# TensorE adds up the queries' products of a gated delta rule from a ring in SBUF, and the routing stands at the second block's end

### Which function is being tuned?

```python
xn = layernorm(x)
# s: the recurrent branch
q, k, v = (silu(causal_conv4(xn @ W) + b) for W, b in ...)     # q, k scaled to length 1 per head
alpha, beta = sigmoid(xn @ Wa + ba), sigmoid(xn @ Wb + bb)
def step(S, t):                                               # S: 16 x 16 for each of 8 * 16 heads
    err = v[t] - einsum('bij,bi->bj', S, k[t])
    S = alpha[t] * S + beta[t] * k[t][:, :, None] * err[:, None, :]
    o[t] = einsum('bij,bi->bj', S, q[t])
s = (rmsnorm(o) * rms_w * sigmoid(silu(xn @ Wgd) @ Wgu)) @ Wo
# the experts
gates = softmax(xn @ gate_w); the two largest of 8, scaled to sum 1
y = sum over the two of weight * (gelu(layernorm(xn @ w1[e] + b1[e])) @ w2[e] + b2[e])
out = x + s * silu(layernorm(y + xn))
```

### What does the change do?

Everything that bears on the queries moves from VectorE's reduction to TensorE. `q_prod` writes its products with the summed index `i` outermost, (i, j, c), into one of two halves of `prod_q`, each for four chunks. For a group of four chunks TensorE adds 16 slices of 256 columns in PSUM with the identity as weights (f32), and VectorE copies the 256 sums out (`q_take`), two groups later. `q_sum` is gone. TensorE's groups stand at fixed places of its program: after units of the first stage, after halves of experts, before the last stage, and after row tiles of the last stage. `finish` collects its own products in `acc` and adds the queries' sums at its end. The queries' factors `qg` are laid out (n, i, c). Buffers are shared in other ways to make room, `x_ps` has half its size (a transpose waits for the one before it to be read), and SyncE's loads and stores of blocks stand elsewhere. The routing stands after block 1's `finish`.

```diff
-MID = 21
+QG = 4
+NQ = NCH // QG
+Q_UNITS = {47: 1, 51: 2, 60: 3, 64: 4, 68: 5, 72: 6, 81: 7, 85: 8, 114: 9, 121: 10, 125: 11, 129: 12, 136: 13, 142: 14, 146: 15,
+     150: 16}
+Q_SCATTER = 23
+Q_HALVES = {1: 24, 13: 25, 15: 26, 17: 27, 19: 28, 21: 29, 23: 30, 25: 31, 27: 32, 38: 33, 40: 34, 42: 35, 44: 36, 46: 37, 48: 38,
+     50: 39, 52: 40, 64: 41, 66: 42, 68: 43, 70: 44, 72: 45, 74: 46, 76: 47}
+Q_NORM = 58
+Q_LAST = {3: 59, 8: 60, 12: 61, 17: 62, 22: 63, 27: 64}
...
-        qg = sb("qg", [P, NCH, CH, DH])
+        qg = sb("qg", [P, NCH, DH, CH])
...
+            def queries(upto):
+                while nq[0] < upto:
+                    q = nq[0]
+                    src = prod_q[:, q % 2, :].rearrange("p (k i x) -> p k i x", k=QG, i=DH)
+                    pe.wait_ge(s["pq_full"], QG * (q + 1))
+                    if q > 0:
+                        pe.wait_ge(s["q_free"], q)
+                    for i in range(DH):
+                        last = nc.tensor.matmul(q_ps[:, 0:QG * DH * CH].rearrange("p (k x) -> p k x", k=QG), ident[:, :], src[:, :, i, :], start=i == 0, stop=i == DH - 1)
+                    last.then_inc(s["q_full"], 1)
+                    nq[0] = q + 1
...
                 for w in range(UNITS):
                     unit(tau, w)
+                    queries(Q_UNITS.get(tau * UNITS + w, 0))
...
+            queries(Q_SCATTER)
+            for j in range(KC):
+                rows_in(0, j)
             hidden(0)
             for u in range(2 * TILES):
...
                 expert_out(u)
+                queries(Q_HALVES.get(u, 0))
...
+            queries(Q_NORM)
             for n in range(NG):
...
                 last.then_inc(s["s_full"], 1)
+                queries(Q_LAST.get(n, 0))
...
-            def q_prod(n):
-                chain_done(max(at_s[0], at_s[1], at_q[1]))
-                at_q[0] = step(V.tensor_tensor(pq, bc_mid(state, CH),
-                                               qg[:, n, :, :].rearrange("p (o c) i -> p o c i", o=1).broadcast_to([P, DH, CH, DH]), ALU.mult))
-
-            def q_sum(n):
-                chain_done(max(at_q[0], at_o[0], at_o[1]))
-                at_q[1] = step(V.tensor_reduce(oj[:, n, :, :], pq, AX, ALU.add))
+            def q_prod(tau, n):
+                c = tau * NCH + n
+                g, k = c // QG, c % QG
+                chain_done(max(at_s[0], at_s[1]))
+                dst = prod_q[:, g % 2, k * CSQ:(k + 1) * CSQ].rearrange("p (i j c) -> p i j c", i=DH, j=DH)
+                V.tensor_tensor(dst, last_of(state.rearrange("p j i -> p i j"), CH),
+                                qg[:, n, :, :].rearrange("p i (o c) -> p i o c", o=1).broadcast_to([P, DH, DH, CH]),
+                                ALU.mult).then_inc(s["pq_full"], 1)
+                at_q[0] = c + 1
+
+            def q_take(tau, m):
+                dve.wait_ge(s["q_full"], tau * NQ + m + 1)
+                V.tensor_copy(oj[:, m * QG:(m + 1) * QG, :, :].rearrange("p n j c -> p (n j c)"),
+                              q_ps[:, 0:QG * DH * CH]).then_inc(s["q_free"], 1)
...
             def chunk(tau, n):
+                if n % QG == 0 and n >= 2 * QG:
+                    chain_done(at_o[1])
+                    q_take(tau, n // QG - 2)
...
+                q_take(tau, NQ - 1)
+                dve.wait_ge(s["q_free"], (tau + 1) * NQ)
+                pre_done(pre(V.tensor_tensor(oj, oj, acc, ALU.add)))
...
-                    if tau == 1 and n == MID:
-                        dve.wait_ge(s["lg_free"], NB)
-                        dve.wait_ge(s["tables_done"], 1)
-                        for hf in range(4):
-                            gating(hf)
-                        dispatch()
                 finish(tau)
+                if tau == 1:
+                    dve.wait_ge(s["lg_free"], NB)
+                    dve.wait_ge(s["tables_done"], 1)
+                    for hf in range(4):
+                        gating(hf)
+                    dispatch()
```

More of the change, by code:

```diff
@@ L115, in bass_delta_moe @@
         w_mean = sb("w_mean", [P, E * KC])
-        x_in = sb("x_in", [P, RING, D])
-        xn_row = sb("xn_row", [P, RING, D])
+        row_flat = sb("row_flat", [P, RING * 2 * XW])
+        x_in = row_flat[:, 0:RING * D].rearrange("p (r d) -> p r d", r=RING)
+        xn_row = row_flat[:, RING * D:2 * RING * D].rearrange("p (r d) -> p r d", r=RING)
+        rowpair = row_flat[:, :].rearrange("p (r a w) -> p r a w", r=RING, a=2)
         xhl = sb("xhl", [P, RING, 2 * D], F16)
-        junk = sb("junk", [P, 2, HID], F16)
+        junk = sb("junk", [P, D], F16)
+        junk_e = xhl[:, 0:2, :]
         stat = sb("stat", [P, RING, 6])
-        rowpair = sb("rowpair", [P, RING, 2, XW])
+        zeros = sb("zeros", [P, XW])
         xT_flat = sb("xT", [P, 2 * 2 * KC * B * (HALO + TB)], F16)
@@ L133, in bass_delta_moe @@
         logits = sb("logits", [P, NG, E])
-        og = sb("og", [P, KC, B * TB])
-        og_parts = og[:, :, :].rearrange("p k c -> p (k c)").rearrange("p (n c) -> p n c", n=4)
+        o_out = sb("o_out", [P, DH, TB])
+        prod_q = sb("prod_q", [P, 2, QG * CH * DH * DH])
+        q_flat = prod_q[:, :, :].rearrange("p h x -> p (h x)")
+        og_parts = q_flat[:, 0:4 * HT].rearrange("p (n c) -> p n c", n=4)
+        og = wp_flat[:, 2 * KC * B * TB:4 * KC * B * TB].bitcast(F32).rearrange("p (k c) -> p k c", k=KC)
         shifted = og_parts[:, 0, :].rearrange("p (g e) -> p g e", e=E)
@@ L160, in bass_delta_moe @@
         wu = sb("wu", [P, NCH, CH, 2 * DH])
-        qg = sb("qg", [P, NCH, CH, DH])
-        work = sb("work", [P, 2 * DH * TB + 3 * CH * DH * DH])
+        qg = sb("qg", [P, NCH, DH, CH])
+        work = sb("work", [P, 2 * DH * TB + CH * DH * DH])
         kg = work[:, 0:DH * TB].rearrange("p (n i c) -> p n i c", n=NCH, i=DH)
@@ L167, in bass_delta_moe @@
         prod_w = tmp[:, 0:CSQ]
-        prod_q = tmp[:, CSQ:2 * CSQ]
-        outer = tmp[:, 2 * CSQ:3 * CSQ]
+        outer = prod_w
         oj = kg
-        o_out = sb("o_out", [P, DH, TB])
         norm2 = sb("norm2", [P, 2, TB])
@@ L204, in bass_delta_moe @@
         act_sb = passing[:, 2 * HID:2 * HID + 2 * MC * 2 * P].rearrange("p (a m t) -> p a m t", a=2, m=MC)
-        y_sb = sb("y_sb", [P, 2, 2, D])
+        y_sb = row_flat[:, 0:4 * D].rearrange("p (u c d) -> p u c d", u=2, c=2)
         fstat = sb("fstat", [P, RING, 6])
-        s_sb = y_sb[:, 0, :, :]
+        s_sb = xT_flat[:, 0:4 * D].bitcast(F32).rearrange("p (a d) -> p a d", a=2)
         oT_v = wp_flat[:, 0:2 * KC * B * TB].bitcast(F32).rearrange("p (g b t) -> p g b t", g=KC, b=B)
-        x_ps = ps("x_ps", [P, 2, 2, HT], F16)
+        x_ps = ps("x_ps", [P, 2, HT], F16)
         h_ps = ps("h_ps", [P, 2, HT])
@@ L215, in bass_delta_moe @@
         y_ps = ps("y_ps", [P, 2, D])
+        q_ps = ps("q_ps", [P, HT])
         d_ps = ps("d_ps", [P, HT])
@@ L222, in unit_ps @@
             return h_ps[:, i, :] if i < 2 else t_ps[:, 2 * (i - 2):2 * (i - 1), :].rearrange("p a b -> p (a b)")
-        xtr_ps = x_ps[:, :, 0, :].rearrange("p r (h k t) -> p r h k t", h=2, k=KC)
+        xtr_ps = x_ps[:, 0, :].rearrange("p (h k t) -> p h k t", h=2, k=KC)
         so_ps = (y_ps[:, 0, :], h_ps[:, 0, 0:D])
@@ L231, in bass_delta_moe @@
         u_full u_free gd_ready stage_out0 stage_out1 stage_out2 stage_out3
-        heads_in heads_free prepared chain o_ready o_out
+        heads_in heads_free prepared chain pq_full q_full q_free o_ready o_out
         gmax gexp dgate sel_ready pre_full ddisp pos_ready et_ready
@@ L248, in bass_delta_moe @@
         xe_in_s, w1_e_s, w2_e_s, y_out_s = ring("xe_in", 2), ring("w1_e", 2), ring("w2_e", 2), ring("y_out", 2)
-        N_CONST = 10 + len(CONSTS)
+        N_CONST = 10
         N_IN = 9
@@ L260, in bass_delta_moe @@
         wqkv_raw = kq_flat[:, TAPS * 3 * D:(TAPS + KC) * 3 * D].rearrange("p (k c) -> p k c", k=KC)
[L261 to L266, removed]
+        wtap = q_flat[:, 0:3 * D]
+        wgd_raw = q_flat[:, 3 * D:3 * D + KC * P].rearrange("p (k c) -> p k c", k=KC)
+        wab_raw = q_flat[:, 3 * D + KC * P:3 * D + KC * P + KC * 2 * H].rearrange("p (k c) -> p k c", k=KC)
+        brow32 = q_flat[0:E, 1100:1100 + HID + D]
+        brow16 = q_flat[0:E, 2048:2048 + HID + D].bitcast(F16).rearrange("p (h c) -> p h c", h=2)
         w1_raw = o_out[:, :, :].rearrange("p j t -> p (j t)").rearrange("p (s h) -> p s h", s=4)
-        w1_ctr = og_parts[:, 3, :]
+        w1_ctr = q_flat[:, 3072:3072 + HID]
         w1_parts = work[:, 0:2 * KC * HID].bitcast(F16).rearrange("p (s h k c) -> p s h k c", s=2, h=2, k=KC)
-        wtap_v = qg[:, :, :, :].rearrange("p n c i -> p (n c i)")[:, 0:3 * D]
-        zeros = pair_flat[:, 0:MC * XW].rearrange("p (c w) -> p c w", c=MC)
+        wtap_v = qg[:, :, :, :].rearrange("p n i c -> p (n i c)")[:, 0:3 * D]
         def f_in(g):
@@ L393, in _ @@
                         if k0 < TILES:
```

(116 more changed lines are left out.)

4 lines of the change are left out of this document (removed).

### What did one profiled run look like?

One profiled execution on the slowest core, in us unless ns is written; L12 is line 12 of the kernel. 1 busy time (PEld: TensorE's weight loads), 2 busy tenths in 40 slices (PEclk: granted clock), 3 DMA queues, 4 the chain that ended last, 5 costly groups with the idle time before them and its releaser, 6 DMA issues.

```text
span 3053.5 us, 26638 instructions
## 1 busy us (share of the span) xinstructions
PE 1426.0 (47%) x7334; PEld 784.3 (26%) x7334; DVE 2915.4 (95%) x4511; ACT 1028.6 (34%) x2541; POOL 1118.9 (37%) x1262
## 2 busy tenths in 40 slices
PE   3979999990000399799988990000003220010001
PEld 1434444440000255455555550000002210000000
DVE  7199999999999999999999999999999999999995
ACT  4445555520000266466655664234430000000000
POOL 5141112200588411511133118998878640020002
PEclk9999999995555699899999995555555565555555
DMA  7459433230344443234332334334543560020001
GB/s 185 159 172 284 139 100 97 92 119 25 95 139 129 147 151 107 92 101 168 111 101 94 112 133 91 58 69 97 124 95 102 164 198 0 12 70 0 0 0 55
DMA packets 305597, 319.68 MB, mean 105 GB/s; under 512 B 33908, under 2 KB 282520, under 8 KB 301224
## 3 DMA queue, kind: packets, MB, share of 16 engines
q1 hardware_dynamic: 280872, 284.35, 30.0%
q0 software_dynamic: 24576, 33.64, 5.4%
HBM read 179.26 MB, written 138.63 MB: 104 GB/s over the span
## 4 chain that ended last, share of the span: by engine, by line
DVE 95%; PE 2%; DMA 1%; issue 1%; POOL 0%; SPq 0%; ACT 0%; POOLq 0%; DVEq 0%
DVE work L1363 11%; DVE work L1349 10%; DVE d_ps L1354 10%; DVE delta L1368 10%; DVE work L1377 10%; DVE work L1382 9%; DVE d_ps L1372 5%; DVE wu L1317 2%; DVE work L1313 2%; DVE work L1358 2%; DVE work L1421 2%; DVE work L1420 2%; DVE work L1288 2%; DVE work L1225 1%; DVE wu L1248 1%; DVE wu L1254 1%
## 5 line engine op out<-in xcount | busy, mean ns | idle before, releaser
L692 PE MATMUL y_ps<-wo_sb,og 128*128 128x256 f32 x128 | 46.9, 503 | 1123.9 <-POOL og L1077 1118.3
L1363 DVE TENSOR_TENSOR work<-work 128x512 f32<-128x512 f32 x512 | 366.5, 716 | 0.6
L1349 DVE TENSOR_TENSOR work<-d_ps,wu 128x512 f32<-128x512 f32 x512 | 351.4, 686 | 0.3
L1354 DVE TENSOR_REDUCE d_ps<-work 128x32 f32<-128x512 f32 x512 | 351.2, 686 | 0.3
L1368 DVE TENSOR_REDUCE delta<-work 128x128 f32<-128x512 f32 x512 | 346.0, 676 | 0.0
L692 PEld LDWEIGHTS y_ps<-wo_sb,og 128*128 128x128 f32 x128 | 31.5, 258 | 1134.8 <-POOL og L1077 657.0
L1377 DVE TENSOR_TENSOR work<-d_ps,qg 128x1024 f32<-128x1024 f32 x256 | 311.8, 1218 | 0.0
L669 PE MATMUL y_ps<-wp,passing 128*128 128x256 f32 x1248 | 311.0, 392 | 0.6 <-ACT passing L830 0.6
L1382 DVE TENSOR_REDUCE work<-work 128x64 f32<-128x1024 f32 x256 | 309.5, 1209 | 0.3
L1026 POOL TENSOR_SCALAR svar<-ssq 128x1 f32<-128x1 f32 x156 | 79.4, 509 | 588.8 <-ACT junk L813 587.6
L1077 POOL TENSOR_TENSOR og<-og,wp 128x1024 f32<-128x1024 f32 x16 | 48.5, 3048 | 586.4 <-DMA wp<-o_scratch 586.4
(11 more groups left out here) (233 smaller groups left out, 3636.8 us busy)
## 6 DMA issues: line engine op xcount, KB each, us to landing
qkv_scratch<-passing SPq DMA_DIRECT2D x96, 256.0 KB, 2.5
kqv<-qkv_scratch SPq DMA_DIRECT2D x24, 1024.0 KB, 9.2
xs_scratch<-rowpair SPq DMA_DIRECT2D x39, 514.0 KB, 4.6
xT<-xs_scratch SPq DMA_DIRECT2D x39, 514.0 KB, 5.0
wp<-w_scratch SPq DMA_DIRECT2D x39, 512.0 KB
wp<-in_w SPq DMA_DIRECT2D x39, 512.0 KB
ys_scratch<-y_sb SPq DMA_DIRECT2D x78, 256.0 KB, 2.6
x_in<-in_x SPq DMA_DIRECT2D x128, 128.0 KB, 2.5
```

The lines of the kernel that those rows point to most:

```text
L1349: at_w[h] = step(V.tensor_tensor(pw[h], bc_mid(st[h], CH), wu[:, n, :, 0:DH].rearrange("p (o c) i -> p o c i", o=1).broadcast_to(CJI), ALU ...
L1354: at_v[h] = step(V.tensor_reduce(vh[h], pw[h], AX, ALU.add))
L1363: at_o[h] = step(V.tensor_tensor(po[h], kg[:, n, :, :].rearrange("p (o i) c -> p o i c", o=1).broadcast_to(JIC), bc_mid(uj[:, n, h * HJ:(h ...
```

### What were the times without the change?

| what | value |
|---|---|
| median of three runs | 3058.27 us (3055.48 to 3065.88) |
| the profiled execution's own time | 3055.24 us, span 3053.5 us |
| VectorE busy | 2915.4 us, 95% of the span |
| TensorE busy | 1426.0 us (47%), weight loads 784.3 us |
| GpSimd busy | 1118.9 us (37%) |
| ScalarE busy | 1028.6 us (34%) |
| chain of work that ended last, VectorE's share | 95% |
| VectorE's waits | 52.7 us for the first heads, 16.1 and 11.6 us in the setup, 3.3 us in the routing |

### Faster or slower?

Slower: a run takes 2.5% more time than it did.

The changed kernel takes 3134.48 us (median; 3131.17 to 3142.58) where the kernel before takes 3058.53: 1.0249 times as long, with a 95% interval of 1.0221 to 1.0277. VectorE has lost the work that it was meant to lose, and the kernel is slower all the same.

A forecast was written before the change was run, and what follows sets the result against it. VectorE bounded the old kernel; afterwards TensorE's path would set the end: selection near 810, experts from 1085 to 1975–2050, norms' 465 us to about 2500, last stage's 317 to 2825 us. Range 2765 to 2880.

The forecast's parts named there:

- VectorE loses the reduction and gets small copies back: VectorE, per block: the 309.5 us reduction goes, 64 copies of about 0.3 us, some 20 us, come back.
- A block of VectorE takes 309 us: VectorE, middle block: about 35 us less, counting a little overlap of neighbouring instructions, so 344 us becomes about 309.
- The selection comes some 40 us later than before, near 810 us: TensorE, routing at block 1's end: the selection it waited for at 772 us comes near 810.
- The experts start near 1085: TensorE holds the experts until group 23, chunk 28 of block 2, is multiplied, near 1085 us.
- 24 groups of sums add 4 us each to the experts: TensorE, experts: 24 groups of 16 quarter-microsecond matmuls add about 95 us to about 795, ending near 1975 to 2050.
- The norms take the 465 us that they took: After the experts: norms, bound by GpSimd, take the 465 us TensorE stood idle, ending about 2500.
- The last stage takes 317 us and ends some 130 us after VectorE: Kernel's end: 39.6 us a block, 317 for eight, ending near 2825; VectorE done some 130 us earlier.
- The way to slower that was named: Experts: each of 24 groups costs 12 us more in mutual TensorE and VectorE waits; end near 3110; slower 0.04.

### Why was the prediction wrong?

**The main cause is the halved transpose buffer, to which the prediction gave no price.** The change made room for the queries' sums in PSUM, the memory that TensorE writes into, by giving `x_ps` one bank instead of two, so that each group of transposes of the first stage waits until ScalarE has copied out the one before it. In the trace that is a gap of 4.2 us ahead of 30 of the 56 groups, 152 us over the first stage, and slower units of 24 matmuls behind the gaps (6.9 to 8.1 us in the stretch that was read, where 5.4 were). TensorE falls behind, and VectorE, which has become faster, waits for TensorE: 193 us in the first two blocks. With the second buffer given back and all else as changed the kernel took 2931.6 us instead of 3134.5; the same wait put alone into the kernel before made it 3251.8 instead of 3062.6. Both show it: about 200 us either way, and without it the change is a gain of 4.2%.

Point by point:

- *VectorE loses the reduction and gets small copies back.* Right. Its busy time fell by 295.7 us (2915.4 to 2619.7). The reduction's 309.5 went, 64 copies of 418 ns came (26.7 us; predicted 20), and the queries' factors, laid out the other way, are quicker to write (30.0 us to 18.3).
- *A block of VectorE takes 309 us.* Right where VectorE is let alone: with the second buffer given back and an eighth of the adding a middle block took 309.00 us, 306.29 of them busy. In the kernel as changed, blocks took 313 to 341 behind the routing and over 380 ahead of it, because of waits.
- *The selection comes some 40 us later than before, near 810 us, because the routing now stands at the block's end.* This is the step that failed. It took TensorE's first stage as it was, with 85 us idle between its end and the selection, and put both things that the change adds to this stage at nothing: the wait of the single buffer and 16 groups of sums. The stage ended near 1005 us instead of 687, and the selection came at 1037. With the second buffer given back the stage ended at 801 us: of the 318 us the buffer takes 204, and the remaining 114 are the groups (16 times 7.07 us). The wait put alone into the kernel before, without any groups, moved the stage's end to 938 us. The groups alone did little harm, since most of their time fell into the 85 us: the selection then came at 833, after 23 us of VectorE's waits for sums.
- *The experts start near 1085.* They started at 1322; with two buffers at 1117, 32 us later than said.
- *24 groups of sums add 4 us each to the experts.* Mis-sized: 7.07 us each. The row of the kernel before that was read for it (an expert's output) shows 8 matmul records in 1.99 us, but a matmul in f32 leaves two records (2048 for 64 groups of 16), so these were four matmuls. The halved `x_ps` costs here too: 68 us of waits for ScalarE's copies, while another wait for ScalarE shrank from 43.8 to 8.1. 170 + 68 - 36 = 202 us, and the experts did grow from 796 to 1000 us (first transpose to last output matmul). With an eighth of the adding the kernel with two buffers took 75 us less, not 24 times 6 us: TensorE then waited 56 us among the experts for VectorE, at a lower granted clock (0.93 against 0.97).
- *The norms take the 465 us that they took.* They took 507, and 510 with two buffers. GpSimd's gathers there rose from 1768 ns to 2020 in the mean; why, no run shows.
- *The last stage takes 317 us and ends some 130 us after VectorE.* Right: 312 us from its first matmul to the span's end, and VectorE's last instruction 121 us ahead of that end.

So the new order of things was seen rightly, that the chain of experts, norms and last stage and no longer VectorE sets the end, and it was given a wrong start. Even with the buffer put right the time, 2931.6, lies above the range that was given (2765 to 2880): the experts started 32 us late and ended at 2114 us where 1975 to 2050 was said, by the price of a group of sums above all, and the norms took 45 us more. The way to slower that was named, waits of the experts for VectorE and of VectorE for the sums, was not the one that came: TensorE waited for none of VectorE's products among the experts, and behind the routing VectorE waited 61 us for sums in all. That the 3110 us given for it lie near the 3134.5 measured is chance.

### What carries over to other kernels?

When a change needs a bank of PSUM, look at who gives it up: a buffer that goes from two to one ties two engines' programs together at that place, and the price is the other engine's turn up to its copy (here 4.2 us ahead of 30 of 56 groups of transposes), not the copy's 0.6 us. Whether putting the copy first in ScalarE's turn would have served as well as a second buffer, no run shows. An engine that has slack has it at one place, and a change that makes its partner faster and gives it more to do uses the slack up from both sides. A cheap test is to put the new wait alone into the old kernel.

### What did the runs show of the hardware?

A matmul in f32 of 256 columns leaves two records, and 32 of them took 7.07 us with a granted clock of 1.00 (984 to 991 us of the changed kernel): some 0.44 us for the matmul, about 4 cycles of 2.4 GHz a column. A unit of 24 matmuls in f16 of 512 columns took 5.38 us in the kernel before, about one cycle a column. The Trainium skill's page "FP8 and Floating Point Precision", section "TensorE Precision Notes", says that true FP32 takes 4 passes through the array; the trace agrees with four, in two records.

TensorE's granted clock falls with the gaps: in these stretches (stretch, length, busy of TensorE and the others, then the granted clock, the third number from the end) it was 0.98 and 0.97 in the kernel before and 0.85 in the kernel after, as means between its levels of 1.2 and 2.4 GHz, after idling 4.2 us ahead of most of its transposes. With the wait put alone into the kernel before, the two stretches show 0.85 as well; with the second buffer given back to the changed kernel, 0.95 and 0.99.

```profile
80.00:180.00 100.00, 92.96 (x493) 42.63 (x491) 34.56 (x53) 51.90 (x135) 20.77 (x22) 0.98 0.54 172
180.00:360.00 180.00, 171.50 (x930) 79.73 (x931) 179.28 (x276) 94.68 (x242) 40.33 (x43) 0.97 0.68 213
```

```profile
80.00:180.00 100.00, 75.42 (x353) 32.30 (x352) 6.03 (x15) 32.23 (x81) 8.42 (x14) 0.85 0.27 83
180.00:360.00 180.00, 133.97 (x598) 57.64 (x597) 121.52 (x169) 67.30 (x178) 29.19 (x30) 0.85 0.56 180
```

So the wait costs more than its own length: a turn of a unit and its transposes, 5.44 us before (85.07 to 90.51 in the trace), took 12.65 and 11.48 us after (90.17 to 102.82 to 114.30). 4.20 us of that is the gap, the rest of the difference, 3.0 and 1.8 us, the slower matmuls.

The two buffers of the run that repaired the change lie in two banks. The Trainium skill's page "PSUM — Partial Sum Buffer", section "PSUM bank collisions raise a hardware error", asks for that: accesses of two engines have to be kept apart by bank, or by quadrant of the partitions within a bank, and not by address. The transposes and ScalarE's copies take all 128 partitions, so by this rule two halves of one bank are no two buffers. No run here shows a collision or uses one bank's two halves as buffers.
